# Filler products in the tensor engine's waits between stages, an earlier group load, and values projected in their tile's first turn

## The edit

A helper `stay_warm` issues n products of 128 x 128 weights with 512 columns, which nothing reads, into a bank that is free at that place. It is called at the end of the patch stage (one ahead of every other of the twelve small jobs), in the first two turns of both window stages (8 and 5) and at their end (14), in the `mlp` stage's last two turns (17 and 7), at the end of `cos` (8), at the start of the router (8, for 6 shorter ones), in its first two turns (14 and 8) and at its end (18). The window stages issue the load of the next stage's first group in turn 15 instead of at the end. In the cosine attention, tile n's values are projected in turn n instead of turn n + 6, until turn 6 into the bank `ps_o`; the ring of values has 8 slots for 2, each zeroed by a memset of its own, and the ring of queries and keys 6 for 4.

```diff
@@ -232,6 +232,12 @@
...
+def stay_warm(pe, w, bank, n):
+
+    for _ in range(n):
+        pe.matmul(bank[:, 0:512], w["ff1_high"][:, 0, 0:P], w["ff1_high"][:, 0, 0:512], start=True, stop=True)
+
+
 def split_weights(dve, raw, high, low, steps):
@@ -467,7 +473,9 @@
...
                         *((V_COL + c, "ffn_qkv", "ln1", 2 * DIM + c * HALF, HALF) for c in range(2))]
-                for at, name, norm, c0, rows in jobs:
+                for n, (at, name, norm, c0, rows) in enumerate(jobs):
+                    if n % 2 == 0:
+                        stay_warm(pe, w, ps_h[1], 1)
                     last = layer(pe, ps_h[0][0:rows, at:at + 1],
@@ -687,6 +695,10 @@
...
                             load_res(j + 2)
+                    if i == L_OUT + 8:
+                        for par in range(2):
+                            sp.wait_ge(stored[par], 32)
+                        sp.dma_start(w["group_x"][:, :, :], first_group).then_inc(w[f"{kind}_group_loaded"], 16)
                     j = part_of(i, L_V + 1)
@@ -694,11 +706,8 @@
...
-                for s in stored:
-                    sp.wait_ge(s, 16)
                 if kind == "tok":
                     sp.wait_ge(rows_placed, 32)
-                sp.dma_start(w["group_x"][:, :, :], first_group).then_inc(w[f"{kind}_group_loaded"], 16)
                 for s in stored:
@@ -793,10 +802,16 @@
...
                         project_qk01(part_of(i, 0))
+                        if i == 0:
+                            stay_warm(pe, w, ps_t[0], 8)
                     if part_of(i, 1) is not None:
                         project_qk2(part_of(i, 1))
+                        if i == 1:
+                            stay_warm(pe, w, ps_t[0], 5)
                     if tile(i, L_PV) is not None:
                         project(tile(i, L_PV))
+                pe.wait_ge(pt_ready, 2 * NT)
+                stay_warm(pe, w, ps_t[0], 14)
@@ -928,10 +943,10 @@
...
     loaded = w["done"]["cos"], w["counts"]["cos"]
-    L_N, L_P, L_K, L_S, L_V, L_T, L_PV, L_O = 1, 2, 4, 5, 6, 6, 7, 8
+    L_N, L_P, L_K, L_S, L_T, L_PV, L_O = 1, 2, 4, 5, 6, 7, 8
     TURNS = NT + L_O + 1
-    VRING = 2
-    QRING = 4
+    VRING = L_PV + 1
+    QRING = 6
     STEPS = 11
@@ -974,7 +989,7 @@
...
-        vblk_zeroed, ones_set = mem.sem("vblk_zeroed"), mem.sem("ones_set")
+        slot_zeroed, ones_set = mem.sem("slot_zeroed"), mem.sem("ones_set")
         capped, gain_set, constants_set = mem.sem("capped"), mem.sem("gain_set"), mem.sem("constants_set")
@@ -990,6 +1005,10 @@
...
+        def values_bank(i):
+
+            return ps_o if i < L_PV else ps_x
+
         def done_by(i, lag):
@@ -1004,13 +1023,16 @@
...
                     wait(pe, qk_copied, n)
-                    wait(pe, v_even, done_by(i, L_V))
-                    wait(pe, v_odd, done_by(i, L_V))
+                    if i >= L_PV:
+                        pe.wait_ge(v_even, n + 1)
+                        pe.wait_ge(v_odd, n + 1)
                     layer(pe, ps_x[:, 0:2 * DIM], [big[0:HALF, 0, columns(n)], big[0:HALF + 1, 1, columns(n)]],
...
                 def project_values(i, n):
-                    wait(pe, qk_copied, done_by(i - 1, 0))
+                    bank = values_bank(i)
+                    if i >= L_PV:
+                        pe.wait_ge(qk_copied, n)
                     wait(pe, v_even, n)
@@ -1018,7 +1040,7 @@
...
                                 c0 = 2 * DIM + odd * HALF
-                                last = pe.matmul(ps_x[span(odd, SEQ), span(a, HALF)], big[0:rows, c, n * P + a * SEQ:n * P + (a + 1) * SEQ],
+                                last = pe.matmul(bank[span(odd, SEQ), span(a, HALF)], big[0:rows, c, n * P + a * SEQ:n * P + (a + 1) * SEQ],
                                                  qkv_w[0:rows, c, c0:c0 + HALF], start=(c == 0), stop=(c == 1))
@@ -1053,8 +1075,9 @@
...
                     pe.wait_ge(pt_ready, n + 1)
-                    pe.wait_ge(v_even, n + 1)
-                    pe.wait_ge(v_odd, n + 1)
+                    pe.wait_ge(v_even, min(n + L_PV, NT))
+                    pe.wait_ge(v_odd, min(n + L_PV, NT))
+                    pe.wait_ge(ones_set, 2)
                     wait(pe, o_done, n)
@@ -1075,8 +1098,8 @@
...
                 for i in range(TURNS):
-                    if tile(i, L_V) is not None:
-                        project_values(i, tile(i, L_V))
+                    if tile(i, 0) is not None:
+                        project_values(i, tile(i, 0))
                     if tile(i, L_PV) is not None:
@@ -1089,24 +1112,25 @@
...
                         turn_qk(i, tile(i, L_K))
+                stay_warm(pe, w, ps_x, 8)
...
                 act.activation(scale_exp[:, :], scale_min[:, :], ACT.Exp).then_inc(gain_set, 1)
-                act.wait_ge(ones_set, 2)
                 for i in range(TURNS):
...
                         act.activation(qkT[:, n % 2, :, :].rearrange("p m t -> p (m t)"), ps_k[0:HALF, :], ACT.Copy).then_inc(qkt_ready, 1)
-                    n = tile(i, L_V)
+                    n = tile(i, 0)
                     if n is not None:
+                        act.wait_ge(slot_zeroed, min(n + 1, VRING))
                         act.wait_ge(v_mm, n + 1)
...
                         act.activation(vblk[span(0, SEQ), n % VRING, :, :, span(0, HD)],
-                                       ps_x[span(0, SEQ), 0:DIM].rearrange("p (a b d) -> p a b d", a=2, d=HD),
+                                       values_bank(i)[span(0, SEQ), 0:DIM].rearrange("p (a b d) -> p a b d", a=2, d=HD),
                                        ACT.Copy).then_inc(v_even, 1)
@@ -1135,8 +1159,9 @@
...
             def _(pool):
-                pool.memset(vblk[:, :, :, :, :], 0.0).then_inc(vblk_zeroed, 1)
-                pool.wait_ge(vblk_zeroed, 1)
+                for slot in range(VRING):
+                    pool.memset(vblk[:, slot, :, :, :], 0.0).then_inc(slot_zeroed, 1)
+                pool.wait_ge(slot_zeroed, VRING)
                 for hh in range(2):
@@ -1208,12 +1233,13 @@
...
                 for i in range(TURNS):
-                    n = tile(i, L_V)
+                    n = tile(i, 0)
                     if n is not None:
+                        dve.wait_ge(slot_zeroed, min(n + 1, VRING))
                         dve.wait_ge(v_mm, n + 1)
...
                         dve.tensor_copy(vblk[span(1, SEQ), n % VRING, :, :, span(1, HD)],
-                                        ps_x[span(1, SEQ), 0:DIM].rearrange("p (a b d) -> p a b d", a=2, d=HD)).then_inc(v_odd, 1)
+                                        values_bank(i)[span(1, SEQ), 0:DIM].rearrange("p (a b d) -> p a b d", a=2, d=HD)).then_inc(v_odd, 1)
                     n = tile(i, L_PV)
@@ -1337,6 +1363,8 @@
...
                             last.then_inc(turned, 1)
+                    if isinstance(i, int) and i == GROUPS + 1:
+                        stay_warm(pe, w, ps_h[0], 7)
                     if active(1):
@@ -1355,6 +1383,8 @@
...
                                       start=False, stop=True).then_inc(summed, 1)
+                        if isinstance(i, int) and i == GROUPS:
+                            stay_warm(pe, w, ps_h[0], 17)
@@ -1579,7 +1609,7 @@
...
             def _(pe):
-                keep_warm(pe, w["ident"], ps_e, 6)
+                stay_warm(pe, w, ps_e, 8)
                 pe.wait_ge(const_set, 4)
@@ -1591,6 +1621,8 @@
...
                                   [w["cos_proj"][0:HALF, 0, :], w["cos_proj"][0:HALF + 1, 1, :]]).then_inc(projected, 1)
+                        if g < 2:
+                            stay_warm(pe, w, ps_l, 14 - 6 * g)
                     g = at(i, L_TURN)
@@ -1623,6 +1655,7 @@
...
                         pe.matmul(ps_2[0:RH2, :], w["r_o2"][:, :], h1[:, :], start=True, stop=True).then_inc(h2_mm, 1)
+                stay_warm(pe, w, ps_a[0], 18)
```

## What the kernel has to compute

```python
# token block: x (4096 tokens, 192 features)
x = layernorm(patches @ patch_w + patch_b) * g + b + positions
identity = x
x = ff(x)                                   # gelu(x @ ff1_w + ff1_b) @ ff2_w + ff2_b
x = window_attention(x) + identity          # 12 heads, windows of 64 tokens
x = ff(x) + x
# cosine attention, over the 64 images at each position
q, k, v = split(layernorm(h) @ in_proj.T + in_proj_b)
a = softmax((normalize(q) @ normalize(k).T) * exp(min(logit_scale, log(100))))
h = h + (a @ v * head_scale) @ out_w.T + out_b
# routed block on z = layernorm(h)
bits = argmax(router(z))                    # two bits for each token
y = z + bits0 * (softmax(q @ k.T / 4) @ v @ wo.T + bo)
y = y + bits1 * (gelu(ln(y) @ fc1.T + b) @ fc2.T + b)
out = h + y + low_rank[2 * bits0 + bits1](y)
```

## Baseline

| | |
|---|---|
| Time, median of 3 runs | 1153.22 us (1152.29 to 1160.07) |
| Profiled execution | 1152.1 us, its span 1150.3 us |
| TensorE busy (matmul) | 1068.6 us, 93% of the span |
| VectorE, ScalarE, GpSimd busy | 744.9, 591.6, 497.2 us |
| Granted TensorE clock, mean | 0.954 of full |

### One profiled run, no edit

The page is one execution under the profiler, slowest core; times in us unless marked ns, Lnnn a source line. Parts: engine busy times, 40 slices in busy tenths (PEclk is TensorE's granted clock), DMA queues, the critical chain, the costliest instruction groups (busy, mean ns, idle before and its releaser), DMA issues. The chain is left out here.

```text
span 1150.3 us, 27925 instructions
## 1 busy us (share of the span) xinstructions
PE 1068.6 (93%) x10396; PEld 904.2 (79%) x10396; DVE 744.9 (65%) x1585; ACT 591.6 (51%) x1065; POOL 497.2 (43%) x703
## 2 busy tenths in 40 slices
PE   6999998899997999978999986986999979999997
PEld 6988897778885888864777776754888868899987
DVE  4667675388885687753777765861888864445533
ACT  0333333288874555644777764762778752332231
POOL 3456646267775321114666651211677750201110
PEclk8999999799999999987999997997899999999999
DMA  9743342113231111100000003862133311322221
GB/s 249 197 159 96 96 137 83 42 57 112 85 98 54 45 41 42 55 28 1 2 3 3 3 3 94 259 202 55 57 112 86 100 50 51 85 70 56 74 68 42
DMA packets 99898, 90.54 MB, mean 79 GB/s; under 512 B 19142, under 2 KB 93449, under 8 KB 98762
## 3 DMA queue, kind: packets, MB, share of 16 engines
q1 hardware_dynamic: 93386, 82.73, 24.6%
q10 hardware_dynamic: 6400, 6.29, 1.6%
HBM read 54.26 MB, written 34.73 MB: 77 GB/s over the span
## 5 line engine op out<-in xcount | busy, mean ns | idle before, releaser
L224 PE MATMUL patch_ps_patch<-front_patch_w,patch_raw 128*128 128x192 f32 x384 | 66.8, 332 | 8.3 <-DMA patch_raw<-in_patches 8.3
L519 POOL TENSOR_TENSOR patch_hT_low<-patch_hT,patch_hT_high 128x512 fp32r<-128x512 f32 x48 | 65.6, 1386 | 14.1 <-DVE patch_hT_high L567 13.8
L224 PEld LDWEIGHTS patch_ps_patch<-front_patch_w,patch_raw 128*128 128x128 f32 x384 | 64.2, 194 | 9.2 <-DMA patch_raw<-in_patches 7.6
L224 PE MATMUL last_ps_f<-weights_fc,last_hT 128*128 128x192 f32 x384 | 67.0, 328 | 0.8 <-ACT last_hT L1915 0.8
L224 PEld LDWEIGHTS last_ps_f<-weights_fc,last_hT 128*128 128x128 f32 x384 | 62.2, 190 | 2.6 <-ACT last_hT L1915 1.7
L1915 ACT ACTIVATE last_hT<-last_ps_h,weights_ffn_shift 128x512 f32<-128x512 f32 x48 | 33.1, 690 | 57.6 <-PE last_ps_h L264 57.6
L1943 POOL TENSOR_TENSOR last_rstd<-last_vare,last_power 128x4 f32<-128x4 f32 x8 | 8.1, 1014 | 122.7 <-DVE last_vare L1976 122.7
L224 PE MATMUL cos_ps_x<-weights_cos_qkv,by_token 97*128 97x384 f32 (+1 forms) x128 | 54.3, 551 | 5.3 <-ACT cos_qk L1125 2.4
L871 POOL TENSOR_TENSOR ffn_probs<-ffn_probs,ffn_rtotal 128x768 f32<-128x768 f32 x32 | 47.1, 1472 | 27.7 <-DVE ffn_rtotal L922 27.7
L871 POOL TENSOR_TENSOR tok_probs<-tok_probs,tok_rtotal 128x768 f32<-128x768 f32 x32 | 47.1, 1472 | 26.8 <-DVE tok_rtotal L922 26.7
L489 ACT ACTIVATE patch_hT<-patch_ps_h,weights_ff_b 128x512 f32<-128x512 f32 x48 | 33.1, 690 | 48.5 <-PE patch_ps_h L264 42.7
(11 more groups left out here) (304 smaller groups left out, 3339.6 us busy)
## 6 DMA issues: line engine op xcount, KB each, us to landing
patch_raw<-in_patches SPq DMA_DIRECT2D x8, 1536.0 KB, 7.7
scratch_y<-front_yT ACTq DMA_DIRECT2D x16, 384.0 KB, 8.3
weights_part_xs<-scratch_y SPq DMA_DIRECT2D x16, 384.0 KB, 3.6
scratch_zn<-router_znT SPq DMA_DIRECT2D x16, 384.0 KB, 3.6
weights_part_xs<-scratch_zn SPq DMA_DIRECT2D x16, 384.0 KB, 3.5
ffn_res<-scratch_zb SPq DMA_DIRECT2D x16, 200.0 KB, 2.7
scratch_x<-patch_x SPq DMA_DIRECT2D x8, 384.0 KB, 3.0
tok_res<-scratch_x SPq DMA_DIRECT2D x16, 192.0 KB, 2.6
```

The lines of the kernel that those rows point to most:

```text
L224: last = pe.matmul(out, a, b, start=(n == 0), stop=(n == len(lhs) - 1))
L519: pool.tensor_tensor(hT_low[:, k, :], hT[:, k % HRING, :], hT_high[:, k, :].bitcast(F32), ALU.subtract).then_inc(h_low, 1)
```

## Timing with the edit

Change in run time: -0.35%.

| | before | changed |
|---|---|---|
| Time, median of 20 runs each | 1153.32 us (1151.46 to 1160.07) | 1152.39 us (1144.29 to 1157.23) |
| Ratio to before | 1 | 0.9965 (95% interval 0.9950 to 0.9981) |
| Profiled execution, its span | 1152.1 us, 1150.3 us | 1152.31 us, 1150.5 us |
| Granted TensorE clock, mean | 0.954 | 0.976 |

A forecast was written before the change was run, and what follows sets the result against it. The prediction took TensorE to bound the filled stages, with half clock at their boundaries. Its gains came to about 25 us, less 2 for fillers that run into real work, giving 1130 us, between 1116 and 1146.

The forecast's parts named there:

- the clock falls to half at the stage boundaries, after waits, and fillers in the waits hold it up: Cosine fill, router's first turns, second window stage's start: half clock after TensorE waits; most fillers lie in waits, clock stays up.
- half of the half-clock time comes back: Second window stage's start: about 16 us at half clock, half of that less what ScalarE's copies keep is gained, 6 us.
- Cosine fill: Start of the cosine stage: six turns of 3 us fall to about 2.2 us, gaining 5 us, plus 1 for earlier transposes.
- Cosine drain: Cosine stage's last six turns: lose the values, some 0.5 us each, and the clock's dip there; 3 to 4 us gained.
- Patch end and first window stage: First window stage gives 4 to 5 us; no separate term is given for the end of `patch`.
- Router fill: Router's first turns: about 17 us at half clock, but DMA and VectorE share the waits, so 3 us gained.
- Second window stage: Its first ten groups of products run about 16 us at half clock; 6 us gained.
- Early load: Group load of 3.11 us leaves the path, last store and barrier take nearly that: 1 us at each of two places.
- The cold start of `mlp`: Start of the `mlp` stage: 1 us gained for its cold start.

## Afterwards

### Why the prediction was wrong, although the clock rose as it said

The forecast was 1130 us from 1153, a gain of 2%; measured was a ratio of 0.9965 (0.9950 to 0.9981), medians of 1152.39 and 1153.32 us. **The main cause: the half-clock time that the fillers took away was worth 0.7% and not 2%, as the other engines bound much of those stretches and the fillers themselves and dips elsewhere took a part back; and moving the values took about half of that 0.7%.** With the values left in their late turn and all else of the change kept, the kernel took 0.9927 of the time before (0.9894 to 0.9959); with the fillers taken out and the values moved it took 1.0086 (1.0054 to 1.0117); with neither, only the early load, 0.9994 (0.9968 to 1.0019). So the fillers gain 0.7%, some 8 us, and the values' move costs 0.9% without them and 0.4%, some 4 us, with them, where the intervals overlap a little. Of the 19 us that are missing from the forecast, about 15 are the fillers' smaller gain and about 4 the values' move.

Point by point:

- *Right: the clock falls to half at the stage boundaries, after waits, and fillers in the waits hold it up.* The mean granted clock went from 0.954 to 0.976, the half-clock time from about 106 to about 55 us. Taking the fillers out of the changed kernel cost 1.2%.
- *Wrong: half of the half-clock time comes back.* This was the method behind the largest terms (all terms add up to 25 to 27 us, of which 25 were used), and it gives 25 us for the 51 us that went away. The measured gain in the profiled pair was -0.2 us, and in the ratio 4 us. The fillers by themselves show it too: over 12 executions each the mean clock was 0.979 with fillers and unmoved values and 0.948 with the early load alone, about 70 us of half clock for a gain of some 8 us, a ninth and not a half. The trace with fillers and unmoved values is 5.2 us shorter than that of before. It gains 12.3 us (1.0 in the first window stage, 2.1 in `mlp`, 5.8 in the cosine fill, 2.6 in the second window stage, 0.4 behind each of the window stages) and loses 7.1 us (2.5 at the end of `patch`, 2.2 in the router, 2.3 at its end, 0.1 ahead of the change). The Trainium skill, page "TensorE: Matmul & The Clock Gate", section "Terms", has the same rule, a penalty of the throttled time times one half, and by it the gain in the profiled pair would be an estimated 25 us; the measurement decides.
- *Cosine fill, mis-sized.* The forecast took a turn to be the 3 us of a window of the profile, and a turn at half clock is 3.51 us. It put a turn with the values in it at 2.2 us, and it is 2.31 us, but the second turn's products wait 1.28 us more for a copy of the first turn's values. Forecast 6 us with the transposes before it, measured 3.2 us with the values in it and 5.8 us with the values left out (22.4 us before, 19.2 and 16.6 us). At full clock a fill turn without values is 2.14 us, with 0.58 us of TensorE waiting for a copy. The clock gave the gain, and the values took 2.6 us of it back, the same in all four traces with fillers and moved values. That is the part of the move's cost that is shown. Without fillers the fill took 28.2 us instead of 22.4.
- *Cosine drain, not as forecast, and its cause open.* The forecast was 3 to 4 us less, as six turns lose 0.5 us of products each and a dip of the clock. In the changed kernel's trace it is 2.7 us more (26.9 instead of 24.2 us), with 13.7 us at half clock instead of 3.4. But the same last turns took 24.1 us with 3.4 us at half clock when 27 fillers elsewhere were out (six at the end of `patch`, thirteen in the first window stage's first turns, eight behind the cosine stage's last products), and 22.9 us with none when all fillers were out. So with the dip of before the missing products give 0.1 us, with no dip 1.3 us, and with a long dip there is a loss. Three unread products in each of the six turns raised the mean clock over all executions from 0.976 to 0.981 and took the ratio from 0.9965 to 0.9932 (0.9908 to 0.9957, so the intervals overlap); the trace with them has 24.3 us there, which the trace with the 27 fillers out has without them. That the missing values make long dips more frequent is therefore likely and not shown.
- *Patch end and first window stage, wrong in sign.* Forecast 4 to 5 us less for the first window stage; measured 2.0 us more at the end of `patch` and 0.4 us less in the window stage. The six fillers at the end of `patch` stand ahead of the jobs that end the stage, and the clock fell to half through them (0.39 us each at first, 0.80 us at the end). In the window stage's fill TensorE had 2.0 us to wait for ScalarE's copies; the eight fillers put there took 3.24 us at half clock, and so took at once what the clock gave later. With these 27 fillers out (those six, the thirteen in the window stage's first turns and the eight at the cosine stage's end), the kernel was at 0.9931 (0.9907 to 0.9955) instead of 0.9965.
- *Router fill, mis-sized.* Forecast 3 us, measured 0.3 us, although most of its 17 us of half clock are gone: TensorE had waited there for the other engines (6.9 us for VectorE's `router_h`) and still does (5.0 us). In three other kernels with the same fillers this interval even took 1.5 to 2.2 us more than before.
- *The router's end, which the sum left out.* The interval to the next stage became 2.3 us longer. TensorE's wait of 2.15 us, as long as before, was now followed by half clock, and so it was in all four traces that have the change's fillers and nothing in this wait. Seven fillers in the wait took 3.4 us off the interval.
- *Second window stage, mis-sized.* Forecast 6 us, measured 2.8 us after its first query copy and about 1.2 us in the ten products ahead of it.
- *Early load, mis-sized.* Forecast 2 us for two places; measured alone 0.9994 (0.9968 to 1.0019), and 0.5 us at each place in the traces. That the last store and the barrier take the rest is argued and not shown.
- *The cold start of `mlp`, under-sized.* Forecast 1 us, measured 2.1 us in the stage.

The step that failed, in one sentence: the prediction took about half of the half-clock time for a gain, stage by stage, where the fillers' clock gave back about a ninth of it, and it counted the values' move as 3 to 4 us less in the cosine stage's drain with next to no cost in the fill, where it cost 2.6 us of the fill, and the drain took 26.9, 24.1 or 22.9 us by where the dips fell, against 24.2 before.

Dips also come and go with the execution. The changed kernel took 1144.29 us at a clock of 0.982 and 1157.23 us at 0.971, with the same program. The Trainium skill, page "TensorE: Matmul & The Clock Gate", section "Part 1: The HAM clock gate (the "warmup" mystery)", says that the number of slow products at the start of one kernel differs from run to run with the phase of the clock's monitor. The traces here agree that the length of such a stretch differs: near 20 us, in code that is the same in all eight kernels, half clock lasted 6.8 us in four traces and 10.2 us in the other four. That the phase is the reason, no run here shows.

### What to carry to other kernels

In this kernel products that nothing reads paid in a wait that TensorE had anyway, in front of work that TensorE itself bounded, as the seven in the router's last wait. Among the last jobs of the patch stage, with real work behind them, they were a cost. Time at half clock is not a sum to be halved: ask of each stretch first whether TensorE is what the others wait for there. A dip seen in one trace is one draw: the same last turns of the cosine stage took 26.9, 24.1 and 22.9 us in three kernels, so look at a second trace before a stage's loss is put down to the edit. And where a change has two halves, time each half alone, as here a gain of 0.7% and a loss of about 0.4% summed up to something that looked like no effect.

### What the runs showed of the hardware that was not expected

- A kernel can become faster by more work: twenty-five more unread products, eighteen in the cosine stage's last turns and seven in a wait of the router, took the ratio from 0.9965 (0.9950 to 0.9981) to 0.9921 (0.9895 to 0.9947).
- The clock fell with no wait of TensorE ahead of it. Through the small jobs at the end of `patch`, products of one column with a filler of 512 columns ahead of every other job, the trace has TensorE busy all the time from 207 to 219 us, and the granted clock went from 1.00 to 0.69 and 0.50 (windows of the changed kernel):

```profile
213.00:216.00 3.00, 3.00 (x16) 2.81 (x15) 0.00 (x0) 0.00 (x0) 0.00 (x0) 0.69 0.53 186
216.00:219.00 3.00, 3.00 (x12) 2.83 (x12) 0.00 (x0) 0.00 (x0) 0.00 (x0) 0.50 0.22 76
```
- A short wait can be followed by half clock or not. In the same place of the router TensorE waited 2.15 to 2.16 us in seven kernels: the products behind it ran at full clock in the three without the change's fillers and at half clock in the four with them. What decides it, no run shows.
